# Forming the next stage's normalised activations inside the attention, mixture and time-mix stages

### What is the reference?

```python
def _layernorm(x, axis=-1, eps=1e-05):
    m = jnp.mean(x, axis=axis, keepdims=True)
    v = jnp.var(x, axis=axis, keepdims=True)
    return (x - m) / jnp.sqrt(v + eps)
...
x = L0_attn_a_x
x = x + _L0_attn_a_ref(_layernorm(x, axis=-1), ...)   # decay attention
x = x + _L0_ffn_ref(_layernorm(x, axis=-1), ...)      # mixture of 8 experts, top 2
x = x + _L0_attn_b_ref(_layernorm(x, axis=-1), ...)   # attention of 16 heads of 8
x = x + _L0_ffn_ref(_layernorm(x, axis=-1), ...)      # mixture again
x = x + _L1_attn_a_ref(_layernorm(x, axis=-1), ...)   # time mix
x = x + _L1_ffn_ref(_layernorm(x, axis=-1), ...)      # product keys
x = x + _L1_attn_b_ref(_layernorm(x, axis=-1), ...)   # state space
x = x + _L1_ffn_ref(_layernorm(x, axis=-1), ...)      # product keys again
```

### Which lines change?

Norm can now work on units of any width and with any pair of PSUM banks, and its steps are separate methods. The first mixture, the attention, the second mixture and the time mix each form z for the stage that follows, unit by unit, after the add has made that part of x final. The four stages after them (attention, second mixture, time mix, first product keys) have no norm of their own; they take z as it stands in zT (NormDone). The matmuls, squares, logarithms, exponentials and multiplications are written between the stage's other work; those of the last units follow behind the last add, ahead of the barrier. In the mixture the loop over chunks is written out, where two middle chunks were a loop on the engines before. In the attention, VectorE's memset of `slots` moves behind the first `rests`.

```diff
 class Norm:
+    UNITS = [(c * CW, CW) for c in range(NC)]
...
+    def pe_centre(self, e, c):
+        b, before = self.centre_of(c)
+        if before is not None:
+            e.wait_ge(self.z_ready, before + 1)
+        e.matmul(self.bank(b, c), self.k.centre[:, :], self.k.xT[:, self.tokens(c)],
+                 start=True, stop=True).then_inc(self.centred_ready, 1)
...
 def mixture(nc, k, z_there=True):
-        ln = Norm(k, sem, "moe")
+        ln = NormDone() if z_there else Norm(k, sem, "moe")
+        PIECE = 256
+        AFTER = N // PIECE - 2
...
         def every_chunk(e, body):
-            body(0)
-            with e.Fori(1, NC - 1) as c:
+            for c in range(NC):
                 body(c)
-            body(NC - 1)
...
                         second(c, x)
+                        if c >= 1:
+                            if x in (1, 5):
+                                after.pe_centre(e, 2 * (c - 1) + x // 4)
+                            if x in (3, 7):
+                                after.pe_var(e, 2 * (c - 1) + x // 4)
                 every_chunk(e, body)
+                e.wait_ge(x_done, NC)
+                for i in (AFTER, AFTER + 1):
+                    after.pe_centre(e, i)
+                for i in (AFTER, AFTER + 1):
+                    after.pe_var(e, i)
...
+                        if c >= 1 and x in (2, 6):
+                            after.act_square(e, 2 * (c - 1) + x // 4)
+                        if c >= 1 and x == 4:
+                            after.act_log(e, 2 * (c - 1))
+                            after.act_rstd(e, 2 * (c - 1))
...
 def head_attention(nc, k):
-        ln = Norm(k, sem, "hd")
+        LAST = B - 1
+        after = Norm(k, sem, "after_hd", units=[(c * CW, CW) for c in range(NC - 1)] + [((LAST - 1) * T, T), (LAST * T, T)],
+                     centre=lambda i: (0, i - 1 if i else None), var=lambda i: (1, i - 1 if i else None))
...
+                        if b == LAST - 1:
+                            if g == 0:
+                                e.wait_ge(max_ready, B * G1)
+                                e.wait_ge(x_done, 2)
+                                after.pe_centre(e, 0)
+                            if g == 4:
+                                e.wait_ge(x_done, 4)
+                                after.pe_centre(e, 1)
+                            if g in (2, 6):
+                                after.pe_var(e, g // 4)
+                        if b == LAST:
+                            if g == 0:
+                                e.wait_ge(x_done, 6)
+                                after.pe_centre(e, 2)
+                            if g == 2:
+                                after.pe_var(e, 2)
+                            if g == 6:
+                                e.wait_ge(x_done, 7)
+                                after.pe_centre(e, 3)
...
 def time_mix_attention(nc, k):
-        ln = Norm(k, sem, "a1")
+        after = Norm(k, sem, "after_a1", centre=lambda c: (c % 2, c - 2 if c >= 2 else None),
+                     var=lambda c: (2 + c % 2, c - 2 if c >= 2 else None))
...
+                    if c >= 2:
+                        after.pe_var(e, c - 2)
                     if c:
                         out(c - 1)
+                        e.wait_ge(x_done, c)
+                        after.pe_centre(e, c - 1)
...
-                for c in range(0, NC, 2):
-                    weights(c)
-                    gate(c)
-                    if c + 2 < NC:
-                        mixed_in(c + 2)
-                    gate(c + 1)
-                    weights(c + 1)
-                    if c + 3 < NC:
-                        mixed_in(c + 3)
+                weights(0)
+                gate(0)
+                mixed_in(2)
+                gate(1)
+                weights(1)
+                mixed_in(3)
+                after_unit(0)
+                weights(2)
+                gate(2)
+                gate(3)
+                after_unit(1)
+                weights(3)
+                after_unit(2)
+                after_unit(3)
...
                     e.wait_ge(ek_ready, c + 1)
+                    if c >= 2:
+                        after.dve_chunk(e, c - 2)
...
+            if s is mixture and k.stage == 3:
+                mixture(nc, k, z_there=False)
+            elif s is product_keys and k.stage == 7:
+                product_keys(nc, k, z_there=True)
```

More of the change, by code:

```diff
@@ L52, with __init__ @@
 class Norm:
-    def __init__(self, k, sem, name):
+    UNITS = [(c * CW, CW) for c in range(NC)]
+    def __init__(self, k, sem, name, units=None, centre=None, var=None):
         self.k = k
+        self.units = units or self.UNITS
+        self.centre_of = centre or (lambda c: (c, None))
+        self.var_of = var or (lambda c: (NC + c % 2, c - 2 if c >= 2 else None))
         self.centred_ready = sem(name + "_centred_ready")
@@ L63, in __init__ @@
         self.z_ready = sem(name + "_z_ready")
-    def pe(self, e):
[L67 to L83, removed]
-            if c + 2 < NC:
-                centre(c + 2)
-        e.wait_ge(self.log_ready, NC)
@@ L88, in act, with bank @@
-    def act(self, e, after=lambda c: None):
-        k = self.k
-        e.preload_act_table_set("natural_log_exp_and_others")
[L92 to L111, removed]
+    def bank(self, b, c):
+        at, n = (b if isinstance(b, tuple) else (b, 0)), self.units[c][1]
+        return self.k.bank[at[0]][:, at[1]:at[1] + n]
@@ new lines, in tokens, with wait_z, pe_var @@
+    def tokens(self, c):
+        lo, n = self.units[c]
+        return slice(lo, lo + n)
+    def wait_z(self, e, n):
+        e.wait_ge(self.z_ready, n)
+    def pe_centre(self, e, c):
[4 more added lines that the diff above has]
+                 start=True, stop=True).then_inc(self.centred_ready, 1)
+    def pe_var(self, e, c):
+        b, before = self.var_of(c)
+        e.wait_ge(self.square_ready, c + 1)
+        if before is not None:
+            e.wait_ge(self.log_ready, before + 1)
+        e.matmul(self.bank(b, c), self.k.mean[:, :], self.k.sq[:, c % 2, 0:self.units[c][1]],
+                 start=True, stop=True).then_inc(self.var_ready, 1)
@@ new lines, in act_square, with act_log @@
+    def act_square(self, e, c):
+        e.wait_ge(self.centred_ready, c + 1)
+        if c >= 2:
+            e.wait_ge(self.var_ready, c - 1)
+        e.activation(self.k.sq[:, c % 2, 0:self.units[c][1]], self.bank(self.centre_of(c)[0], c),
+                     ACT.Square).then_inc(self.square_ready, 1)
+    def act_log(self, e, c):
+        e.wait_ge(self.var_ready, c + 1)
+        e.activation(self.k.logv[:, c % 2, 0:self.units[c][1]], self.bank(self.var_of(c)[0], c), ACT.Ln,
+                     bias=self.k.eps_ln[:, 0:1]).then_inc(self.log_ready, 1)
@@ new lines, in act_rstd, with dve_chunk @@
+    def act_rstd(self, e, c):
+        e.wait_ge(self.log_ready, c + 1)
+        if c >= 2:
+            e.wait_ge(self.z_ready, c - 1)
+        n = self.units[c][1]
+        e.activation(self.k.rstd[:, c % 2, 0:n], self.k.logv[:, c % 2, 0:n], ACT.Exp,
+                     scale=-0.5).then_inc(self.rstd_ready, 1)
+    def dve_chunk(self, e, c):
+        e.wait_ge(self.rstd_ready, c + 1)
+        e.tensor_tensor(self.k.zT[:, self.tokens(c)], self.bank(self.centre_of(c)[0], c), self.k.rstd[:, c % 2, 0:self.units[c][1]],
+                        ALU.mult).then_inc(self.z_ready, 1)
@@ new lines, in pe, with act @@
+    def pe(self, e):
+        n = len(self.units)
+        self.pe_centre(e, 0)
+        self.pe_centre(e, 1)
+        for c in range(n):
+            self.pe_var(e, c)
+            if c + 2 < n:
+                self.pe_centre(e, c + 2)
+        e.wait_ge(self.log_ready, n)
+    def act(self, e):
+        n = len(self.units)
+        e.preload_act_table_set("natural_log_exp_and_others")
+        self.act_square(e, 0)
+        self.act_square(e, 1)
+        for c in range(n):
+            self.act_log(e, c)
+            if c + 2 < n:
+                self.act_square(e, c + 2)
+            self.act_rstd(e, c)
@@ L113, in dve_chunk, with dve, wait_z, pe @@
+    def dve(self, e):
+        for c in range(len(self.units)):
+            self.dve_chunk(e, c)
+class NormDone:
+    def wait_z(self, e, n):
+        pass
+    def pe(self, e):
+        pass
+    def act(self, e):
+        e.preload_act_table_set("natural_log_exp_and_others")
     def dve_chunk(self, e, c):
[L114 to L117, removed]
+        pass
@@ L119, in dve @@
     def dve(self, e):
-        for c in range(NC):
-            self.dve_chunk(e, c)
+        pass
 CUT = 12
@@ L432, in _ @@
                 for c in range(NC):
-                    e.wait_ge(ln.z_ready, c + 1)
+                    ln.wait_z(e, c + 1)
                     if c >= 1:
@@ L532, in _, with mixture @@
                                         ALU.add).then_inc(x_done, 1)
-def mixture(nc, k):
+def mixture(nc, k, z_there=True):
     ctx, sb, sem = phase(nc, k)
     with ctx:
```

(99 more changed lines are left out.)

15 lines of the change are left out of this document (8 added, 7 removed).

### What did one profiled run look like?

The page is one execution under the profiler, slowest core; times in us unless marked ns, Lnnn a source line. Parts: engine busy times, 40 slices in busy tenths (PEclk is TensorE's granted clock), DMA queues, the critical chain, the costliest instruction groups (busy, mean ns, idle before and its releaser), DMA issues. The chain is left out here.

```text
span 1462.7 us, 19216 instructions
## 1 busy us (share of the span) xinstructions
PE 1057.5 (72%) x5273; PEld 666.9 (46%) x5273; DVE 1197.2 (82%) x3683; ACT 633.0 (43%) x1000; POOL 462.4 (32%) x429
## 2 busy tenths in 40 slices
PE   6679975888879985437777777856665177777766
PEld 3337741333337742116656666512222066666556
DVE  4559987677269968599999999389997899999994
ACT  4357762344557763433222332365553332333221
POOL 2239972000039952220000000059994200000000
PEclk9789995699989997656666666779998566666667
DMA  6000005222000000000000000000000000000001
GB/s 168 1 0 1 0 11 142 37 46 33 2 0 1 1 0 0 0 1 1 1 0 0 0 0 0 2 0 0 0 0 1 0 1 1 0 0 0 0 1 30
DMA packets 28271, 17.63 MB, mean 12 GB/s; under 512 B 2843, under 2 KB 27180, under 8 KB 28204
## 3 DMA queue, kind: packets, MB, share of 16 engines
q1 hardware_dynamic: 25032, 14.22, 4.6%
q10 hardware_dynamic: 3172, 2.62, 0.6%
HBM read 12.44 MB, written 4.19 MB: 11 GB/s over the span
## 5 line engine op out<-in xcount | busy, mean ns | idle before, releaser
L1738 PE MATMUL psum<-rows,onehot 128*128 128x32 f16 x2048 | 200.6, 289 | 61.7 <-DVE WG L2025 58.5
L1738 PEld LDWEIGHTS psum<-rows,onehot 128*128 128x128 f16 x2048 | 199.3, 235 | 65.7 <-DVE WG L2025 42.7
L599 POOL TENSOR_TENSOR hl<-h,hcut 128x512 fp32r<-128x512 f32 x128 | 183.7, 1469 | 45.9 <-DVE hcut L130 45.9
L2011 DVE TENSOR_TENSOR onehot<-low_no,lowT 128x8192 f16<-128x8192 f16 x32 | 147.0, 4599 | 0.5
L1864 POOL TENSOR_TENSOR cand<-tops 128x128 f32<-128x128 f32 (+1 forms) x64 | 26.6, 447 | 378.8 <-DVE tops L1924 378.8
L1432 POOL TENSOR_TENSOR Bu<-Bs,dtu 128x512 f32<-128x512 f32 x64 | 133.8, 2117 | 6.2 <-ACT Bs L1541 5.0
L1820 ACT ACTIVATE high_part_of<-psum 128x512 f32<-128x512 f32 x64 | 42.0, 656 | 193.4 <-PE psum L1738 193.4
L1705 PE MATMUL psum<-M,xn 128*128 128x512 f32 x64 | 60.4, 1099 | 82.3 <-DVE xn L1912 82.3
L1746 PE MATMUL psum<-WG,key_out 128*128 128x256 f32 x256 | 99.3, 571 | 17.6 <-DVE WG L2035 17.6
L130 DVE TENSOR_SCALAR hcut<-h 128x512 uint32<-128x512 uint32 x128 | 110.0, 899 | 0.0
L991 ACT ACTIVATE P<-psum 128x1024 f32<-128x1024 f32 x64 | 65.5, 1024 | 101.9 <-PE psum L1038 101.9
(11 more groups left out here) (294 smaller groups left out, 2265.5 us busy)
## 6 DMA issues: line engine op xcount, KB each, us to landing
slots<-attention_parts SPq DMA_DIRECT2D x32, 96.0 KB
attention_parts<-parts ACTq DMA_DIRECT2D x18, 128.0 KB, 4.0
slots<-attention_parts SPq DMA_DIRECT2D x32, 64.0 KB
xin<-in_L_attn_a_x_dram SPq DMA_DIRECT2D x4, 256.0 KB, 4.6
w<-in_L_ffn_w_dram SPq DMA_DIRECT2D x1, 1024.0 KB, 5.4
slots<-attention_parts SPq DMA_DIRECT2D x32, 32.0 KB
out_dram<-xout SPq DMA_DIRECT2D x4, 256.0 KB, 2.8
attention_parts<-parts SPq DMA_DIRECT2D x6, 128.0 KB, 2.4
```

The costliest lines, as they stand in the source:

```text
L599: e.tensor_tensor(hl[:, x % 4, s, :], h[:, x % 4, s, :], hcut[:, x % 4, s, :], ALU.subtract).then_inc(low_ready, 1)
L1738: mm = e.matmul(k.psum[:, O0 + at // 16, (at % 16) * 4 * HI:(at % 16 + 1) * 4 * HI], onehot[:, a, :, n], rows[:, :, :, :, a * OW + n], sta ...
L2011: e.tensor_tensor(onehot[:, a, :, :], low_no[:, :, :], across(lowT[:, a * OW:(a + 1) * OW], 128), ALU.is_equal).then_inc(oh_ready, 1)
```

### How fast was the old version?

| | |
|---|---|
| time, median of 3 (us) | 1466.19 (1465.23 to 1466.21) |
| profiled execution, its own time (us) | 1464.45 |
| profiled execution, span (us) | 1462.7 |
| VectorE busy (us, share of span) | 1197.2 (82%) |
| TensorE busy (us, share of span) | 1057.5 (72%) |
| ScalarE busy (us, share of span) | 633.0 (43%) |
| GpSimd busy (us, share of span) | 462.4 (32%) |

### Did it help?

Run time went up by 1.1%.

The changed kernel took 1481.02 us (median of 4, 1480.45 to 1483.21) against 1465.71 us before (median of 4). The ratio is 1.0109, with a 95% interval of 1.0091 to 1.0126: 15.3 us slower. The profiled execution of after was the slowest of its four (1483.21 us, span 1481.4 us), that of before the fastest of its four (1464.45 us), so the two traces stand 18.7 us apart where the medians stand 15.3.

A forecast was written before the change was run, and what follows sets the result against it. TensorE was taken to set the pace inside the mixture, busy for all of a 24 us window. Lost 20.9 us against won 12.8 us gave about 8 us slower: 1474 us, range 1462 to 1483.

The forecast's parts named there:

- Twelve added matmuls in each mixture's loop: In each mixture's loop, twelve matmuls of 256 columns at about 0.43 us cost about 5.2 us of a full TensorE.
- the sum: Over the whole kernel: lost 5.2 + 5.2 + 4.5 + 6 = 20.9 us, won 5.9 + 1.9 + 2 + 3 = 12.8 us.
- The price of 0.43 us: On TensorE, two warm matmuls of 512 columns take 1.98 us, about 0.95 each, so one of 256 costs about 0.43.
- The written-out loop: In the mixture, writing out the loop brings nothing, as TensorE shows no gap at the loop's turns.
- The attention's end: At the attention's end, six further matmuls, most of 512 columns, and ScalarE's steps beside them cost about 4.5 us.
- The time mix's body: In the time mix, slow TensorE and ScalarE's norm of chunk 1 delaying kv of chunk 3 cost 6 us, between 2 and 9.
- the price of the boundaries: At stage boundaries, removing the bare norm wins 5.9 (time mix), 1.9 (attention), 2 (second mixture), 3 us (product keys).
- The tail: Behind a stage's last add, the norm of the last two pieces takes about 3.6 us.
- The strongest way to the other side: Added matmuls slip into gaps the records hide and the time mix's chain clears in time: loss about 8 us, 1461 us.
- The 8 us of loss named for this case: For the whole kernel, the loss left if added matmuls fit hidden gaps and the time mix's chain clears in time.

### Why was the prediction right in its direction and short in its size?

The main cause of the measured outcome is that the norm's work cost more where it went than where it had stood. In the two traces the four starts became 25.23 us shorter, but the four stage bodies grew by 22.55 us and their ends by 22.34 us. So the stage boundaries gave back only 2.89 us net, and nearly all that the bodies grew by was lost. With ten of the added matmuls taken out of each mixture's loop, and every wait and every step of ScalarE and VectorE left in, the kernel took 1472.4 us against 1481.0 us, and 1466.1 us before on that chip. That is more than half of the loss, and most of it is TensorE's own time. With the new work left out of the mixtures, of the attention and of the time mix in turn, the stretch that holds all of it shrank by 6.87, 6.02 and 7.32 us, 17.3 us of this in the stages concerned, against a growth of 19.66 us. For the attention and the time mix, what inside them costs the time is read from the traces, except for the table loads.

Point by point:

- The forecast was about 8 us slower, 1474 us; measured were 15.3 us slower, 1481.0 us. The direction and nearly the size of the bodies were right (20.9 us forecast, 22.55 measured), the boundaries wrong.
- Twelve added matmuls in each mixture's loop were to cost 5.2 us on a full TensorE. The mixtures grew by 5.11 and 5.15 us from first to last add, and taking out ten matmuls took back 3.7 us of each. The size is right, and the mechanism for the larger part; that the two agree so closely is luck. Up to the start of the last product the first mixture grew by 3.39 us, less than eleven matmuls of 0.43 us, as TensorE's idle time there fell from 2.50 to 1.40 us. The other 1.72 us lie behind that start: the last add waits for the sixth piece's variance, logarithm, exponential and multiplication, a chain that the sum did not have. The price of 0.43 us was also better than its working: two matmuls of 512 columns, put at 0.95 each, give 0.48 for 256.
- The written-out loop was to bring nothing. With the loop written out and no norm work in it, the mixtures took 73.5 us against 73.4 before. Right.
- The attention's end was put at 4.5 us and came to 6.13. The centring matmuls there share one bank, and two of them waited 0.51 and 0.68 us for VectorE's z of the unit before. Ahead of the last result VectorE multiplies z of the fourth unit first, and its reciprocal comes 1.27 us after the start of the transposing matmuls where it came after 0.69. How much of the difference is these, no run shows, and the body varies by over 1 us between executions of the same code. Slightly short.
- The time mix's body was put at 6 us and grew by 6.16. The mechanism named, kv of chunk 3 waiting for ScalarE, is there (4.24 us), but the sum had no table loads. With the logarithm and exponential in one set, 3.7 us of the body and the end together disappeared. Right in size, partly for another reason.
- The step that failed is the price of the boundaries: 12.8 us won were forecast, 5.9 into the time mix, 1.9 into the attention, 2 into the second mixture and 3 into product keys. Measured were 4.95 us won, 1.42 lost, 0.50 lost and 0.14 lost: 2.89 us won in all. This term is 9.9 of the 11.6 us by which the forecast's 8.1 us fell short of the trace's 19.66. It failed in two ways. The tail was taken as one of 3.6 us; it lengthened the ends by 5.52 us behind the first mixture and 4.14 behind the second, 4.40 behind the attention and 8.28 behind the time mix. The 4.14 us are those of a tail at a TensorE clock of 1.00; the other three ran at a mean of 0.50 to 0.56. Behind the time mix a table load of 1.28 us lay bare besides; it was gone when logarithm and exponential shared a set. The clock does not part ends from starts, though: in the kernel before, the norm at a stage's start had 1.00 at the second mixture, but 0.62 in its first 4.5 us at the time mix and 0.66 in the first 4.4 us at product keys. And the starts were taken to shrink by what the norm had occupied, though it had run beside other work of the stage that now stands alone. At the second mixture's start GpSimd prepares for 6.3 us before its first low part, which came 6.5 us after the start even with the norm there. At the attention's and product keys' starts VectorE's first scaling of z ends only just after GpSimd's memset or cast, 4.53 us for two where they took 0.98. That last reading is from the traces; no run tested it.
- The strongest way to the other side, that the added matmuls slip into hidden gaps, hardly happened. TensorE had no gap until the mixture's last few products, where it waits for GpSimd and ScalarE; there about 1 us in each mixture was absorbed. Elsewhere each matmul of 256 columns pushed the next ones off by 0.43 us. The 8 us of loss named for this case were not added up: of the sum's 20.9 us, 4.5 are left without the mixtures' matmuls and the time mix.

### What carries over to other kernels?

Work that stands bare at a stage's start is not for that reason cheaper inside the stage before: there it costs what the engine that sets the pace spends on it, and its last unit leaves a serial chain behind the last result that must be priced by itself, with every engine taking turns. Before a phase is taken to be pure loss, list what runs beside it (memsets, constants, another chunk in flight), for that comes bare in its place. Look too at what stands ahead of a stage's last result on each engine: one piece of the new work placed before it held the last add back by 1.7 us. And when activations of one table set are mixed into a stage that switches sets, say which set to load, and look for table loads in the timeline.

### What did the runs show of the hardware that was not expected?

- A float32 matmul of 32 columns by 128 cost a full TensorE 0.23 us at 2.4 GHz, one of 256 columns 0.43 us: the time is far from proportional to the columns.
- The same end of a mixture ran with TensorE at a mean clock of 0.56 in the first mixture (211.1 to 215.0 us) and at 1.00 in the second (553 to 556 us): two centrings of 256 columns covered 2.06 us there and 1.13 us here, each after 2.07 us of idle time. It isn't tied to the stage: in other executions with the same code there the two covered 1.13 to 2.06 us behind the first mixture and 1.13 to 2.08 us behind the second. What decided it these rows do not show.
